# Redistributing TensorE, VectorE and GpSimd work inside a 256-step RK4 scan with a GRU and attention in its gaps

## The diff under test

It touches five things.

1. On TensorE the pieces of a head are put at other distances, and within a stage the GRU's gates now come ahead of the head's piece. Scores and weighted values of a wide block are split over two stages.
2. In the stages in which heads run, the coupling products write 16 copies of their columns (`COUPLE_WIDE`) and the rest product 32 (`REST_WIDE`), as long as the GRU has not begun (`u < LAG`).
3. The first stage of a step is rewritten: the square is taken of the unclamped `U`, in parallel with the clamp, and the slow variable's clamp moves into the stage before. The state `h` of the GRU is kept doubled, so that ScalarE's halving goes away.
4. Five sums per step (`SUM0`, `SUM1`, `S1`, `S12`, `S2`) run on GpSimd. VectorE had four instructions for them.
5. The input part of the GRU's gates was added by an fp32 matmul with the identity (`open_gates`); while the scan runs it is now added on VectorE. `LAG` is 73.

```diff
-BASE, PER, LAG = 4 * TW + 6, 8, 71
-WIDE = 16
-LAST_ATTENTION = (BASE + PER * (NB * 16 - 1) + 21) // 4
+BASE, PER, LAG = 4 * TW + 6, 8, 73
+WIDE, COUPLE_WIDE, REST_WIDE = 16, 16, 32
+LAST_ATTENTION = (BASE + PER * (NB * 16 - 1) + 29) // 4
...
 TensorE, distance r of each piece of a head (before -> after; PER = 8)
-                q 0, k 1, v 4, scores 5,      transpose of prob 9,  values 12,       transpose of av 16, output 21
+                q 0, k 1, v 4, scores 4 and 5, transpose of prob 11, values 16 and 17, transpose of av 23, output 29
...
                 if u < T:
+                    r = COUPLE_WIDE if heads and u < LAG else 1
                     pe.wait_ge(t16_ready, k + 1)
-                    products(couple, m.C_hi, m.T16[u % 2][:, SLOT[s], :], True, True).then_inc(couple_done, 1)
-                attention(k)
-                gru_inputs(k)
+                    products(sides(couple[:, 0:S8 * r], r), m.C_hi, m.T16[u % 2][:, SLOT[s], :], True, True).then_inc(couple_done, 1)
                 if v is not None and s == 0:
...
-                if s == 3 and gru_step(u + 1) is not None:
+                if s == 3 and gru_step(u + 1) is not None and opened(gru_step(u + 1)):
                     open_gates(gru_step(u + 1))
+                attention(k)
+                gru_inputs(k)
                 if u <= T and s == 1:
+                    r = REST_WIDE if heads and u < LAG else wide
...
+        @block.gpsimd
+        def _(pool):
+            tt = nc.gpsimd.tensor_tensor
+            for u in range(T):
+                par, i = ring(u)
+                now = m.ring[par][:, i, :, :]
+                pool.wait_ge(state_ready, u + 1)
+                tt(now[:, SUM0, :], now[:, DRIVE, :], now[:, STATE, :], ALU.add).then_inc(sums, 1)
+                pool.wait_ge(sums, 5 * u + 1)
+                tt(now[:, SUM1, :], now[:, SUM0, :], now[:, DRIVE, :], ALU.add).then_inc(sums, 1)
+                pool.wait_ge(v_ready, 4 * u + 2)
+                tt(m.S1[:], m.U[:, 1, 0:3:2, :], now[:, STATE:5:3, :], ALU.subtract).then_inc(sums, 1)
+                pool.wait_ge(sums, 5 * u + 3)
+                pool.wait_ge(v_ready, 4 * u + 3)
+                tt(m.S12[:], m.S1[:], m.U[:, 2, 0:3:2, :], ALU.add).then_inc(sums, 1)
+                pool.wait_ge(sums, 5 * u + 4)
+                tt(m.S2[:], m.S12[:], m.U[:, 2, 0:3:2, :], ALU.add).then_inc(sums, 1)
...
 stage 0 on VectorE
+                if done:
+                    after(a2)
+                    stt(out=m.h_hi[:], in0=m.a1[:], scalar=0.5, in1=m.a2[:], op0=ALU.mult, op1=ALU.subtract).then_inc(h_hi_ready, 1)
+                if fhn:
+                    w0 = step(fma(m.W[:], both(now[:, SLOW, :]), -DT / 2 * PSCALE, now[:, DRIVE:5:4, :]))
+                if u and u <= T:
+                    dve.wait_ge(v_ready, 4 * u + 1)
+                    ts(now[:, STATE, :], U[:, 0, 0, :], CLAMP, -CLAMP, ALU.min, ALU.max).then_inc(state_ready, 1)
+                if fhn:
+                    t1 = step(stt(out=m.t1z[:, 0, :], in0=U[:, 0, 0, :], scalar=-1.0 / 3.0, in1=U[:, 0, 0, :], op0=ALU.mult, op1=ALU.mult))
+                    after(w0)
+                    dve.wait_ge(state_ready, u + 1)
+                    w1 = step(fma(m.W[:, 0, :], now[:, STATE, :], 1.0 + DT / 2, m.W[:, 0, :]))
+                    after(t1)
+                    t2 = step(stt(out=m.t2[:], in0=m.t1z[:], scalar=-CLAMP * CLAMP / 3.0 if u else -3e38, in1=both(now[:, STATE, :]),
+                                  op0=ALU.max, op1=ALU.mult))
...
+                    after(t2, w1)
+                    base = step(fma(U[:, 1, 1:3, :], m.t2[:], DT / 2, m.W[:]))
...
 stage 1 on VectorE, while the scan runs
+                    tt(m.gpre[:, 0:2, :].rearrange("p g n -> p (g n)"), rz[:, 0:2 * S8], m.gi[v // TW % 2][:, v % TW, 0:2 * S8], ALU.add
+                       ).then_inc(gate_pre, 1)
...
 stage 3 on VectorE
+                    dve.wait_ge(sums, 5 * u + 5)
                     s3 = step(fma(m.S3[:], m.S2[:], THIRD, m.late[par][:, i, :, :]))
...
+                if gru:
+                    dve.wait_ge(gate_act, 2 * v + 2)
+                    a2 = step(stt(out=m.a2[:], in0=m.gate[:, 1, :], scalar=1.0, in1=m.gate[:, 2, :], op0=ALU.subtract, op1=ALU.mult))
+                if fhn and u + 1 < T:
+                    after(base)
+                    slow = step(ts(m.ring[par][:, i, SLOW, :], m.NX[:, 1, :], (CLAMP - PSHIFT) / PSCALE, (-CLAMP - PSHIFT) / PSCALE,
+                                   ALU.min, ALU.max))
```

More of the change, by code:

```diff
@@ L77, in allocate_pipeline @@
     m.Wih = sb("Wih", [P, DH, 3 * D])
-    m.drive_a, m.drive_6 = two("drive_a", [P, TW, 2, S8]), two("drive_6_", [P, TW, S8])
-    m.late, m.Z = two("late", [P, TW, 2, S8]), two("Z", [P, TW, 2, S8])
+    m.ring = two("ring", [P, TW, 5, S8])
+    m.late, m.drive_6 = two("late", [P, TW, 2, S8]), two("drive_6_", [P, TW, S8])
     m.U = sb("U", [P, 4, 3, S8])
@@ L83, in allocate_pipeline @@
     m.left, m.left2, m.rest16 = sb("left", [P, 4, S8]), sb("left2", [P, 2, S8]), sb("rest16", [P, S8], BF16)
-    m.R = sb("R", [P, 2, 2, S8])
-    m.t1 = sb("t1", [P, 2, S8])
+    m.S12 = sb("S12", [P, 2, S8])
+    m.t1, m.t1z = sb("t1", [P, 2, S8]), sb("t1z", [P, 2, S8])
     m.t2, m.W, m.Y, m.NX, m.S1, m.S2, m.S3 = (sb(f"pair_{n}", [P, 2, S8]) for n in range(7))
@@ L92, in allocate_pipeline @@
     m.gi = two("gi", [P, TW, 3 * S8])
-    m.gpre, m.gate = sb("gpre", [P, S8]), sb("gate", [P, 3, S8])
-    m.rn, m.a1h, m.a2, m.hhalf = (sb(f"gru_{n}", [P, S8]) for n in range(4))
+    m.gpre, m.gate = sb("gpre", [P, 3, S8]), sb("gate", [P, 3, S8])
+    m.rn, m.a1, m.a2, m.h0 = (sb(f"gru_{n}", [P, S8]) for n in range(4))
     m.h_hi, m.h_lo = sb("h_hi", [P, S8], F16), sb("h_lo", [P, S8], BF16)
@@ L157, in _ @@
             step(v.memset(m.t1[:, 1, :], 1.0 / BETA - 1.0))
+            step(v.memset(m.t1z[:, 1, :], 1.0 / BETA))
             step(v.memset(m.x[:, T:T + 1, :], 0.0))
             for par in range(2):
-                step(v.memset(m.drive_a[par][:, :, 1, :], 0.0))
                 step(v.memset(m.late[par][:, :, 1, :], 0.0))
@@ L167, in _ @@
             step(v.tensor_copy(m.U[:, 0, 0, :], m.cond[:]))
-            step(v.tensor_copy(m.Z[1][:, TW - 1, 0, :], m.cond[:]))
-            step(v.tensor_scalar(m.Z[1][:, TW - 1, 1, :], m.cond[:], -PSHIFT, 1.0 / PSCALE, ALU.add, ALU.mult))
+            step(v.tensor_copy(m.ring[1][:, TW - 1, STATE, :], m.cond[:]))
+            step(v.tensor_scalar(m.ring[1][:, TW - 1, SLOW, :], m.cond[:], -PSHIFT, 1.0 / PSCALE, ALU.add, ALU.mult))
             step(v.tensor_scalar(m.bshift[:], m.bias[:], -PSHIFT, None, ALU.add))
@@ L216, in pipeline @@
     rest = nb[:, WIDE * S8:WIDE * S8 + S8]
+    sides = lambda x, r: x.rearrange("p (r c) -> p r c", r=r)
+    opened = lambda v: v + LAG >= T
+    pren_count = lambda v: 2 * v + 2 if not opened(v) else 2 * (T - LAG) + (v - (T - LAG)) + 1
     by_block = lambda G: G // NH
@@ L283, in attention @@
                         last = mm(psA[:, 0:ROWS], m.wbuf[G % 2][:, 0, h, :], m.qT[j % 2][:, h, :, :], start=(h == 0), stop=(h == DH - 1))
[L284 to L290, removed]
+                    last.then_inc(q_mm, 1)
+                for r in (16, 17):
+                    G = head_of(k, r)
+                    if G is None or r - 16 >= len(chunks(G)):
+                        continue
+                    c, n = chunks(G)[r - 16]
+                    if c == 0:
+                        pe.wait_ge(pt_sb, G + 1)
+                        pe.wait_ge(v_in[G % 2], 64 * (G // 2 + 1))
+                        pe.wait_ge(k_sb, min(G + 2, last_head))
+                        if G:
+                            pe.wait_ge(av_sb, G)
+                        if G % NH == 2 and G > NH:
+                            pe.wait_ge(gi_sb, 6 * by_block(G))
+                    for b in range(B):
+                        part = slice(TW * b, TW * b + TW)
+                        last = mm(psD[part, 0:HD], m.probT[0:n, c, part], m.V[0:n, G % NH, c, b, :],
+                                  start=(c == 0), stop=(P * c + n == width(G)), skip_group_check=True)
+                    if P * c + n == width(G):
+                        last.then_inc(av_mm, 1)
                 G = head_of(k, 1)
@@ L293, in attention @@
                     j = by_block(G)
-                    for h in range(DH):
-                        last = mm(psA[:, ROWS:2 * ROWS], m.wbuf[G % 2][:, 1, h, :], m.qT[j % 2][:, h, :, :],
-                                  start=(h == 0), stop=(h == DH - 1))
-                    last.then_inc(qk_mm, 1)
-                G = head_of(k, 9)
+                    if G:
+                        pe.wait_ge(k_sb, G)
+                    if G >= 3:
+                        pe.wait_ge(av_sb, G - 2)
+                    if G % NH == 4 and G > NH:
+                        pe.wait_ge(gi_sb, 6 * by_block(G))
+                    for h in range(DH):
```

(168 more changed lines are left out.)

140 lines of the change are left out of this document (55 added, 85 removed).

## The program it belongs to

```python
def derivative(q, p, drive, coupling, bias):
    dq = q - q ** 3 / 3.0 - p + drive + jnp.tanh(q) @ coupling.T + bias
    dp = EPSILON * (q + ALPHA - BETA * p)
    return dq, dp
# four derivatives a step (at q, q+DT/2*k1, q+DT/2*k2, q+DT*k3), weighted 1 2 2 1, then clip to +-20
...
def cell(h, x):
    gi = x @ W_ih + b_ih
    gh = h @ W_hh + b_hh
    r, z = sigmoid(i_r + h_r), sigmoid(i_z + h_z)
    n = jnp.tanh(i_n + r * h_n)
    return (1.0 - z) * n + z * h
...
x = x + attention(fhn(cond, cond, x, coupling, bias))     # B, T, D = 4, 256, 256; 16 heads of 128
x = x + moe_ffn(gru(cond, x))                             # 32 experts, top 4
```

## Baseline

| | before |
|---|---|
| median of 3 runs (lowest, highest) | 1593.96 us (1590.19 to 1596.22) |
| the profiled execution, its span | 1585.74 us, 1584.0 us |
| busy: PE, PEld, DVE, ACT, POOL | 1308.7, 1082.1, 1168.4, 738.1, 65.0 us |
| instructions: PE, DVE, ACT, POOL | 22560, 10574, 4108, 77 |

### One profiled run, no edit

How to read it: one execution, slowest core, us unless ns; L and a number is a source line. 1 busy time by engine, 2 the same in 40 slices (tenths; PEclk the granted TensorE clock), 3 DMA queues, 4 the chain that set the end, 5 groups by cost and what they waited for, 6 DMA issues and landing times. The chain is left out here.

```text
span 1584.0 us, 64618 instructions
## 1 busy us (share of the span) xinstructions
PE 1308.7 (83%) x22560; PEld 1082.1 (68%) x22560; DVE 1168.4 (74%) x10574; ACT 738.1 (47%) x4108; POOL 65.0 (4%) x77
## 2 busy tenths in 40 slices
PE   2335888899999999999999999999988876799960
PEld 1224666688888888888888887888887765355640
DVE  7999777779999999998998898899433343523323
ACT  2233444456566566655565565656544324112320
POOL 0000000000000000000000000000000000340016
PEclk9999999999999999999999999999999855799995
DMA  5000222222222222222222222222232002116864
GB/s 204 1 2 16 58 63 71 66 63 78 77 64 78 78 72 70 78 78 63 78 72 69 64 77 65 76 63 78 77 91 78 13 2 88 45 68 182 260 187 119
DMA packets 86365, 124.17 MB, mean 78 GB/s; under 512 B 16608, under 2 KB 59424, under 8 KB 85408
## 3 DMA queue, kind: packets, MB, share of 16 engines
q1 hardware_dynamic: 82976, 111.74, 23.6%
q0 software_dynamic: 3072, 8.39, 1.7%
HBM read 98.05 MB, written 13.63 MB: 71 GB/s over the span
## 5 line engine op out<-in xcount | busy, mean ns | idle before, releaser
L472 ACT ACTIVATE T<-U 128x8 f16<-128x8 f32 x1024 | 214.2, 209 | 418.7 <-DVE U L507 403.4
L255 PE MATMUL bank<-T,C_hi 128*128 128x4 f16 x4096 | 262.1, 168 | 151.7 <-ACT T L472 142.0
L255 PEld LDWEIGHTS bank<-T,C_hi 128*128 128x128 f16 x4096 | 196.1, 103 | 238.3 <-ACT T L472 199.3
L267 PE MATMUL bank<-h_hi,Whh_lo 128*128 128x64 f16 (+1 forms) x3072 | 252.5, 189 | 25.6 <-DVE h_hi L507 25.5
L267 PE MATMUL bank<-h_hi,Whh_hi 128*128 128x64 f16 (+1 forms) x3072 | 252.8, 189 | 0.0
L267 PEld LDWEIGHTS bank<-h_hi,Whh_lo 128*128 128x128 bf16 x3072 | 205.4, 99 | 30.2 <-DVE h_hi L507 29.9
L267 PEld LDWEIGHTS bank<-h_hi,Whh_hi 128*128 128x128 f16 x3072 | 205.7, 98 | 0.1
L473 ACT ACTIVATE T<-U 128x8 f32<-128x8 f32 x1024 | 197.3, 193 | 0.0
L267 PE MATMUL bank<-h_lo,Whh_hi 128*128 128x64 bf16 (+1 forms) x3072 | 173.7, 189 | 0.0
L507 DVE SCALAR_TENSOR_TENSOR U<-bank,U 128x8 f32<-128x8 f32 x768 | 124.8, 162 | 37.3 <-PE bank L255 26.9
L519 DVE SCALAR_TENSOR_TENSOR pair<-t,U 128x16 f32<-128x16 f32 x768 | 134.2, 175 | 0.1
(11 more groups left out here) (193 smaller groups left out, 3175.2 us busy)
## 6 DMA issues: line engine op xcount, KB each, us to landing
wbuf<-in_wqkv SPq DMA_DIRECT2D x128, 384.0 KB, 3.5
wo<-in_wo SPq DMA_DIRECT2D x128, 128.0 KB, 2.2
wgu<-in_wgu SPq DMA_DIRECT2D x32, 352.0 KB, 4.1
V<-vrow SPq DMA_DIRECT2D x512, 16.0 KB, 2.4
wdn<-in_wdn SPq DMA_DIRECT2D x32, 176.0 KB
x_exchange<-V SPq DMA_DIRECT2D x4, 1024.0 KB, 12.6
xe<-x_exchange SPq DMA_DIRECT2D x32, 128.0 KB, 2.6
y_exchange<-y SPq DMA_DIRECT2D x32, 128.0 KB, 3.8
```

The costliest lines, as they stand in the source:

```text
L255: last = mm(bank[:, B * mo:B * mo + B], w[:, k, P * mo:P * mo + P], x[:, B * k:B * k + B], start=(start and mo == 0 and k == 0), stop=(sto ...
L267: last = mm(copies[:, :, at + B * mo:at + B * mo + B], w[:, k, D * g + P * mo:D * g + P * mo + P], x[:, B * k:B * k + B].unsqueeze(1).broa ...
L472: f(m.T16[u % 2][:, SLOT[s], :], m.U[:, s, 0, :], ACT.Tanh).then_inc(t16_ready, 1)
```

## Forecast, written ahead of the run

The scan's loop of tanh, coupling product and VectorE was taken to bound the first 1114 us. Terms 6 + 29 + 49 - 8 = 76 us took 1594 to 1518 us, 8 times in 10 between 1470 and 1590 us.

## Timing with the edit

The edit cost 32.0% of the run time.

The changed kernel takes 2101.84 us (median of 4 runs, 2093.41 to 2106.82), the kernel before 1592.08 us beside it (4 runs, 1587.91 to 1596.22). The ratio is 1.320, 95% interval 1.314 to 1.326: slower by a third, some 510 us.

A forecast was written before the change was run, and what follows sets the result against it.

The forecast's parts named there:

- the pieces no longer pile up: TensorE with scan, heads and GRU: without the fp32 identity product, head pieces stop delaying coupling products; step 4.27 to 4.0 us.
- The rival that the prediction named: VectorE waits for GpSimd's S12 and S2: 0.45 us on 256 steps, ending near 1635 us; any slowdown over 0.5% 0.12.
- Scan alone: First 33 steps, no heads: the clamp leaves the chain ahead of the square, 0.17 us a step, some 6 us gained.
- Scan with heads: About 40 steps before the GRU: wide coupling products and even dealing give 4.05 us for 4.78, 29 us gained.
- All three: About 183 steps of scan, heads and GRU: TensorE loses the identity product; 4.0 us for 4.27, 49 us gained.
- After the scan: GRU with heads, bound by TensorE: two more steps at 4.05 us for longer lag and pipeline, 8 us lost.
- no more slack: VectorE with scan, heads and GRU: 37 instructions for 39, and no more slack than those two fewer.

## Looking back

### Why the prediction was wrong

The prediction said 1518 us, 76 us faster, in four terms by TensorE's and VectorE's step lengths. The kernel took 2102 us, 510 us slower.

**The main cause is SyncE's blocked queue, the `wbuf` load in it above all.** The change moves the output product of a head from distance 21 to 29. SyncE waits for that product before it loads `wo`, and the weights `wbuf` of the head after next, which have nothing to do with it, stand behind this wait. They leave 8 stages later than before, 3 stages less an output product and an issue ahead of their use, and the transfer takes 3.4 us. TensorE's q product waited for it 117 times, 227.2 us in all, with the coupling products that are issued after it. The stores of V stand behind the same wait. With `wo` issued last in each round and nothing else touched, the changed kernel took 1573.55 us, so the order of three lines is worth 528 us; this is the repaired kernel below. The late load alone does part of it in reverse: the kernel before, with its `wbuf` load issued after the V stores and held back to stage 13, 14 and 15 of the head, took 1597, 1850 and 2033 us.

**The step that failed** is "the pieces no longer pile up", which carried 49 of the 76 us. The prediction dealt TensorE's pieces over the stages and took it that each of them finds its input; that wait stood at nothing. It had terms for TensorE, VectorE and GpSimd and none for SyncE, whose program the diff does not touch. But SyncE's wait counts a product that the diff moves. In place of nothing, q waited for 227.2 us, and the step that was to go from 4.27 to 4.0 us went to 6.22 us. That the lead was gone could be seen before the run: the wait in SyncE's program, stages 5 and 13 against a use at 16, and a landing time of 3.5 us on the page against three stages of about 1 us. The size could not be read so easily, as a load held back to stage 13 cost 6 us and one held back to 14 cost 259 us.

**How 227 us of waits become 510.** In the stretch with all three the step grew from 4.24 us (repaired) to 6.22 us, by 1.98 us. Two waits of the changed kernel between 400 and 1500 us, and the busy times (PE, PEld, DVE, ACT, POOL) and granted clock there and in the repaired kernel between 326 and 1100 us:

```profile
PEld bank L294 <- DMA wbuf<-in_wqkv: 150.1, 83, 3.5
...
PEld bank L311 <- issue: 52.0, 88, 2.1
```

```profile
400.00:1500.00 1100.00, 906.08 (x15115) 761.99 (x15114) 737.13 (x6758) 442.64 (x2548) 195.57 (x883) 0.80 0.17 50
```

```profile
326.00:1100.00 774.00, 756.52 (x15597) 637.25 (x15597) 729.54 (x6971) 440.97 (x2632) 201.88 (x913) 1.00 0.25 73
```

With 707 / 4 = 177 steps in the stretch, the wait for `wbuf` is 0.85 us a step and the idle time before the weighted values, behind the V stores, 0.29 us. The remaining 0.84 us goes with slower matmuls: the granted clock fell from 1.00 to 0.80, and TensorE is busy for 5.13 us a step for 4.15 us, with the same 85.5 matmuls. This split is arithmetic from the two traces. No run separates the V stores from the load: with the load alone held back to stage 14, about when it leaves in the changed kernel, the kernel before lost 259 us of the 510, and what share of the other half is the V stores', or comes with the new places of the pieces, stays open. That a late load alone brings the lower clock is shown by the kernel before with the load at stage 15, whose mean clock was 0.806 for 0.95.

**The rival that the prediction named is refuted.** It gave GpSimd's sums as the strongest way to be slower, with 1635 us. S12 and S2 end nearly in time: at 700 us of the repaired kernel S2 runs from 700.33 to 700.59 us, and VectorE starts on it at 700.69, 0.11 us after the start of the `U` ahead of it. In the kernel before that distance was 0.07 us (700.96 to 701.03), so S2 holds VectorE for some 0.04 us a step and not for the 0.45 us that the prediction feared (medians from 326 to 1100 us: 0.107 and 0.076 us). Taking the sums off GpSimd left the blocked kernel at 2102.43 us and the repaired one at 1576.10 us. There is a small trace of contention. A VectorE instruction that starts just after a GpSimd sum takes 0.20 us, and one of the same form that starts just ahead of a sum 0.17 us, as here in the repaired kernel:

```profile
702.98 0.22 POOL L541 TENSOR_TENSOR pair<-U,ring 128x16 f32<-128x16 f32 x1 [0.36 <-DVE U L564]
703.02 0.20 DVE L564 SCALAR_TENSOR_TENSOR pair<-U,ring 128x16 f32<-128x16 f32 x1
...
704.11 0.17 DVE L564 SCALAR_TENSOR_TENSOR pair<-U,ring 128x16 f32<-128x16 f32 x1
...
704.13 0.22 POOL L544 TENSOR_TENSOR S<-pair,U 128x16 f32<-128x16 f32 x1 [0.94 <-DVE U L564]
```

So it is in the whole trace: 248 instructions of this form start 0.02 to 0.06 us after a sum and take 0.195 to 0.211 us, and the 256 that start just ahead of one take 0.165 to 0.171 us. The Trainium skill, "GPSIMD Engine Reference", section 1, states that GpSimd shares its SBUF interfaces with VectorE and that the two contend where VectorE's instruction has two SBUF inputs, as this one has; the row of 0.20 us agrees with it, and the one of 0.17 us shows no such cost, though a sum runs beside it.

**The four terms, as the repaired kernel shows them.** Even without the blocked load the change brings 17 us and not 76.

- Scan alone, 0.17 us a step of gain predicted, none found: by the tanhs counted from 50 to 137 us the step is 87 x 4 / 91 = 3.82 us for 3.74 us. The rewritten first stage is shorter, 1.01 us for 1.11 from one `U` made of a coupling product to the next. But the last one grew from 0.91 to 1.05 us. Its rows in the repaired kernel, and then in the kernel before (`pair<-pair` makes NX, the new state ahead of its clamp):

```profile
119.54 0.17 DVE L564 SCALAR_TENSOR_TENSOR U<-bank,U 128x8 f32<-128x8 f32 x1
...
120.30 0.18 DVE L564 SCALAR_TENSOR_TENSOR pair<-pair 128x16 f32<-128x16 f32 x1
120.51 0.17 DVE L766 TENSOR_SCALAR ring<-pair 128x8 f32<-128x8 f32 x1
120.59 0.17 DVE L564 SCALAR_TENSOR_TENSOR U<-bank,pair 128x8 f32<-128x8 f32 x1
...
121.60 0.17 DVE L564 SCALAR_TENSOR_TENSOR U<-bank,U 128x8 f32<-128x8 f32 x1
```

```profile
121.55 0.17 DVE L507 SCALAR_TENSOR_TENSOR U<-bank,U 128x8 f32<-128x8 f32 x1
...
122.25 0.17 DVE L507 SCALAR_TENSOR_TENSOR pair<-pair 128x16 f32<-128x16 f32 x1
122.46 0.17 DVE L507 SCALAR_TENSOR_TENSOR U<-bank,pair 128x8 f32<-128x8 f32 x1
```

  The slow variable's clamp (L766) moved ahead of the next `U`: from NX to `U` it is 0.29 us now, and was 0.21 us (122.25 to 122.46). The other 0.06 us of the stage lie ahead of NX, where VectorE starts later on S2. This step, from 117.86 to 121.60 us, is 3.74 us, and one in the kernel before was 3.72 us (119.85 to 123.57); some steps of either kernel are longer, which the counts above take in. The prediction took the clamp out of one stage and did not ask what the next one paid.
- Scan with heads, 4.05 us for 4.78 predicted, 189 x 4 / 168 = 4.50 us found. The direction was right. The wide products bring the quick matmul only in part: in this stretch the median matmul of v is 353 ns, where before it was 421 ns and later in the scan 275 ns. The granted clock there reads 0.88, and before it read 1.00 beside the slower matmul, so it does not explain the 421 ns; why they are slow stays open. GpSimd's sums are against the gain here: with them back on VectorE the repaired kernel's step was 4.34 us.
- All three, 4.0 us for 4.27 predicted, 4.24 us found. TensorE's part came true: VectorE's waits for coupling products (L255 before, L264 now) fell from 43.8 us to 11.1 us between 330 and 1100 us. The traces point to VectorE as the next bound: from 500 to 700 us it is busy for 189.13 us, before 189.54 us, and the prediction itself wrote that it had no more slack than its two instructions fewer. That it would hold the step at 4.24 us was not put into the sum. It is not shown to be the only bound: four more VectorE instructions a step, with the sums taken back from GpSimd, made the step only 0.05 us longer (4.29 us).
- After the scan, 8 us of loss predicted. From the last tanh to the end the repaired kernel takes 477.5 us (1578.8 - 1101.3), the kernel before 470.7 us: about as predicted.

### What to carry to other kernels

When a diff moves a piece of work, list every wait that counts it, on the queues too whose program is not in the diff, and for each transfer behind such a wait compare the lead that is left with its landing time. In a queue that takes its entries in order, what waits longest goes last in its round. A loss of busy share on several engines at once, with nearly unchanged counts, can mean that the lead of some transfer has run out; read the waits down to the first row whose releaser is not in the loop.

### What the runs showed that was not expected

The lead has a sharp edge. With three stages left the kernel before lost 6 us (one run, inside the spread of the kernel before, 1584.84 to 1596.71), with two 259 us, with one 443 us. And a wait of 1.6 us a head (165.2 us over 103) took the mean granted clock from 0.947 to 0.855, so that the loss came to 1.57 times the waits (259 / 165.2), at one stage 1.67 times (443 / 265.7).
